# A two-layer graph network: a new setup stage, window sums in pieces of 32 columns, and the cross product moved into the sums

### What does this kernel compute?

```python
# layer 0: x1s, x1v are two linear maps of x, each scaled by a number per node
weight = silu(edge_length_embedded @ W_fc1) @ W_fc2          # w0 w1 w2 w3
gs, gv = x1s[edge_src], x1v[edge_src]
mid0a, mid0b = w0 * gs * e_s, w3 * einsum('euc,ec->eu', gv, e_v) / SQRT3
mid1a = w1[:, :, None] * gs[:, :, None] * e_v[:, None, :]
mid1b = w2[:, :, None] * gv * e_s[:, :, None]
agg = segment_sum(edge_feat, edge_dst) / 4                   # then maps l2, l3 and a sum with x
x = layernorm(x + layer0(x))
# layer 1: the same, with 64 edge inputs, and one more term
m_v3 = w5[:, :, None] * cross(ev, e1[:, None, :]) / sqrt(2)  # agg_s: 96, agg_v: 128 x 3
agg_s, agg_v = segment_sum(mid_s, edge_dst), segment_sum(mid_v, edge_dst)
pre = self_part + agg @ lin2;  x = layernorm(x + gated(pre))
```

### Which lines change?

- Setup: all node inputs are loaded at the start in five pieces, the 50 node tiles use six PSUM banks, ScalarE takes the scaling of the weights, and VectorE's work on destinations is put between node tiles. The scan becomes one product with a triangular matrix. The relative destinations and the first indices stay in SBUF for the edge stages. GpSimd zeroes `sums` in eight pieces.
- Sums: every product has 32 stationary columns and one of four groups of 32 output rows. A tile of 128 edges has 10 products in layer 0 (7 before) and 16 in layer 1 (9 before).
- Cross product: layer 1 makes two message blocks, w5 times the row's vectors and its negative, and TensorE multiplies them by the scaled matches of the other two components; three VectorE operations of 384 elements go and one comes. The row of `table1` shrinks from 224 to 160 numbers.
- Weights of layer 1: four products with 64 rows and 256 columns instead of two with 128 rows and 480 columns.
- Node stages: the output weights are no longer laid out with zeros; layer 1 has products of 32, 32, 32 and 96 columns instead of 192, 64, 128 and 96. Four planes of `sums` are zeroed between the layers instead of three.
- A destination beyond its window is handled tile by tile.

```diff
 # setup_phase
+        CHUNKS = (0, 2, 6, 14, 30, NT)
+        UNIT, RING = 5, 4
+        PIECES = 8
+        x_v, x_s = sb("s_xv", [V3, NPAD]), sb("s_xs", [S, NPAD])
-        ps_node = [ctx.enter_context(nc.psum_tensor(f"s_psn{i}", [P, 512], F32)) for i in range(2)]
+        ps_node = [ctx.enter_context(nc.psum_tensor(f"s_psn{b}", [P, 512], F32)) for b in range(6)]
...
-            nc.gpsimd.memset(sums[:, :, :], 0.0)
+            for c in range(PIECES):
+                nc.gpsimd.memset(sums[:, :, c * step:(c + 1) * step], 0.0)
...
+            def project(n):
+                if n in CHUNKS:
+                    pe.wait_ge(x_in[CHUNKS.index(n)], 32)
+                at_least(pe, h_ready, n - 5)
...
+            between = {11: lowest, 15: highest, 17: spans, 20: totals, 22: lambda: partial(0), 24: lambda: partial(1),
+                       26: lambda: partial(2), 33: table_entries, 37: relative}
+            for n in range(NT):
+                add_c(n)
+                if n in between:
+                    between[n]()
 # edge_phase, TensorE
-                    c0, n = u * layer.tiles_per_product * WPITCH, w[f"fc2_{L}"].shape[1]
-                    last = nc.tensor.matmul(ps_w[j % 2][:, c0:c0 + n], hidden[j % 2][:, u * P:(u + 1) * P], w[f"fc2_{L}"][:, :],
-                                            start=True, stop=True)
+                    for h in range(layer.tiles_per_product):
+                        c0, k = (u + 2 * h) * WPITCH, fc2.shape[0] // layer.tiles_per_product
+                        last = nc.tensor.matmul(ps_w[j % 2][:, c0:c0 + n], hidden[j % 2][k * h:k * h + k, u * P:(u + 1) * P],
+                                                fc2[k * h:k * h + k, :], start=True, stop=True)
...
-                for t in range(TPG):
-                    product(t, slice(0, 64), 0, 64, 0, n=3, first=True, end=(L == 0))
-                    product(t, slice(64, 128), 2, 0, 3, first=True)
-                    product(t, slice(64, 128), 0, 128, 3)
-                    if L == 1:
-                        product(t, slice(0, 64), 3, 320, 4, end=True)
-                        product(t, slice(64, 128), 3, 384, 4)
-                for t in range(TPG):
-                    product(t, slice(64, 96), 1, 192, 3, end=True)
-                    for c in range(3):
-                        last = product(t, slice(96, 128), 1, 224 + V * c, c, end=(c == 2))
+            def tile_sums(out, m, m5, opens, closes):
+                def product(g, c0, f, which, n=1, first=False, end=False):
+                    return nc.tensor.matmul(out[32 * g:32 * g + 32, c0:c0 + n, :], m[:, f:f + 32],
+                                            m5[:, which:which + n, :], start=first and opens, stop=end and closes)
+                product(0, 0, 64, 0, n=3, first=True)
+                product(1, 0, 96, 0, n=3, first=True)
+                product(2, 0, 128, 3, first=True)
+                product(3, 3, 224, 0, first=True)
+                if L == 0:
+                    product(2, 1, 160, 3)
+                    product(3, 3, 256, 1)
+                    product(0, 3, 0, 3, end=True)
+                    product(1, 3, 32, 3, end=True)
+                    product(2, 2, 192, 3, end=True)
+                    return product(3, 3, 288, 2, end=True)
+                product(2, 1, 160, 3)
+                product(3, 0, 352, 2)
+                product(0, 3, 0, 3, end=True)
+                product(1, 3, 32, 3, end=True)
+                product(2, 2, 320, 1)
+                product(3, 0, 480, 1)
+                product(2, 2, 448, 0)
+                product(3, 1, 384, 0)
+                product(2, 3, 256, 1)
+                product(3, 1, 416, 2)
+                product(2, 3, 288, 2, end=True)
+                return product(3, 2, 192, 3, end=True)
 # edge_phase, VectorE
-                    nc.vector.tensor_tensor(comps(cross_a), e3(3), comps(r[:, :, 96:192]), ALU.mult)
-                    nc.vector.tensor_tensor(comps(cross_b[:, :, :]), e3(2), comps(r[:, :, 128:224]), ALU.mult).then_inc(crossed, 1)
...
-                    nc.vector.tensor_tensor(m[:, :, 320:416], cross_a, cross_b[:, :, :], ALU.subtract).then_inc(subtracted, 1)
...
-                    last = nc.vector.tensor_tensor(comps(m[:, :, 320:416]), w_v(192), comps(m[:, :, 320:416]), ALU.mult)
+                    nc.vector.tensor_tensor(comps(m[:, :, 320:416]), w_v(192), comps(r[:, :, 64:160]), ALU.mult)
+                    last = nc.vector.tensor_tensor(comps(m[:, :, 416:512]), w_v(224), comps(r[:, :, 64:160]), ALU.mult)
 # layer0_nodes_phase, GpSimd
-            nc.gpsimd.memset(sums[:, 0:3, :], 0.0)
+            nc.gpsimd.memset(sums[:, :, :], 0.0)
 # layer1_nodes_phase, TensorE
-                nc.tensor.matmul(o[:, 0:O1], staged[b][:, 1, :], w["out1"][:, 0:192], start=True, stop=False)
-                nc.tensor.matmul(o[:, 0:64], staged[b][:, 0, :], w["out1"][:, 192:256], start=False, stop=False)
-                nc.tensor.matmul(o[:, 64:O1], staged[b][:, 2, :], w["out1"][:, 256:384], start=False, stop=False)
-                nc.tensor.matmul(o[:, 0:V3], staged[b][:, 3, :], w["out1"][:, 384:480], start=False, stop=True).then_inc(out_mm, 1)
+                for c in range(3):
+                    at = V if c == 2 else 0
+                    nc.tensor.matmul(o[:, V * c:V * c + V], staged[b][:, c, :], w["out1"][:, at:at + V], start=True, stop=True)
+                nc.tensor.matmul(o[:, V3:O1], staged[b][:, 3, :], w["out1"][:, 2 * V:2 * V + S1], start=True, stop=True).then_inc(out_mm, 1)
```

More of the change, by code:

```diff
@@ L127, in setup_phase @@
-        lo_row, extra_row, before_row = (sb(n, [1, G], I32) for n in ("lo_row", "extra_row", "before_row"))
-        scan = [sb(f"scan{i}", [1, G]) for i in range(2)]
+        CHUNKS = (0, 2, 6, 14, 30, NT)
+        STORES = (0, 5, 10, 15, 20, 25, 30, 35, 40, 45, 48, NT)
+        UNIT, RING = 5, 4
+        PIECES = 8
+        x_v, x_s = sb("s_xv", [V3, NPAD]), sb("s_xs", [S, NPAD])
+        l2, l3 = sb("s_l2", [MID, 4, P]), sb("s_l3", [MID, S + V])
+        dst_by_group = sb("dst_by_group", [GP, GQ, GE], I32)
@@ L129, in setup_phase @@
+        lo_f, hi_f, span_f, extra_f, part_sum = (sb(n, [GP, GQ]) for n in ("lo_f", "hi_f", "span_f", "extra_f", "part_sum"))
+        total = sb("total", [GP, 1])
+        span_i, lo_i = sb("span_i", [GP, GQ], I32), sb("lo_i", [GP, GQ], I32)
+        entries = sb("entries", [GP, GQ, TAB], I32)
+        earlier = sb("earlier", [GP, GP])
         lo_all = sb("lo_all", [P, G], I32)
-        lo_all_f = sb("lo_all_f", [P, G])
         dst_tile = sb("dst_tile_i", [P, T], I32)
-        dst_rel = sb("dst_rel_new", [P, T])
@@ L141, in setup_phase @@
[L141 to L148, removed]
+        part_a = [sb(f"part_a{b}", [P, D]) for b in range(4)]
+        h0 = sb("h0", [P, RING * UNIT, D])
@@ new lines, in setup_phase @@
+        ps_out = ctx.enter_context(nc.psum_tensor("ps_out", [P, 512], F32))
+        ps_before = ctx.enter_context(nc.psum_tensor("ps_before", [P, 512], F32))
+        ps_node = [ctx.enter_context(nc.psum_tensor(f"s_psn{b}", [P, 512], F32)) for b in range(6)]
+        node_in, attr_in, weights_in, l_in = (sem(n) for n in ("node_in", "attr_in", "weights_in", "l_in"))
+        x_in = [sem(f"s_x_in{c}") for c in range(len(CHUNKS) - 1)]
+        dst_in, dtile_in, index_in = sem("dst_in"), sem("dtile_in"), sem("s_index_in")
@@ new lines, in setup_phase @@
+        pool_made, out0_done, out0_scaled, scaled = (sem(n) for n in ("pool_made", "out0_done", "out0_scaled", "scaled"))
+        low, grp, totalled, counted = (sem(n) for n in ("low", "grp", "totalled", "counted"))
+        lo_out, lo_in, tab_out, tab_in = (sem(n) for n in ("lo_out", "lo_in", "tab_out", "tab_in"))
+        node_mm, part_ready, h_ready = (sem(n) for n in ("s_node_mm", "s_part_ready", "s_h_ready"))
+        h_out = [sem(f"s_h_out{r}") for r in range(RING)]
+        rel_made, made = sem("rel_made"), sem("made")
@@ L186, in _ @@
[L186 to L189, removed]
+            for q in range(2):
+                sp.dma_start(w["index"][q][:, :], d["src"][:, 2 * TPG * q:2 * TPG * (q + 1)]).then_inc(index_in, 16)
+            for c in range(len(STORES) - 1):
+                store(c)
+                if STORES[c + 1] == 15:
+                    sp.wait_ge(low, 2)
+                    sp.dma_start(d["lo_dram"].rearrange("(p q) -> p q", q=GQ), lo_i[:, :]).then_inc(lo_out, 16)
+                if STORES[c + 1] == 20:
+                    sp.wait_ge(lo_out, 16)
+                    sp.dma_start(lo_all[:, :], d["lo_dram"].rearrange("(a g) -> a g", a=1).broadcast_to([P, G])).then_inc(lo_in, 16)
+                if STORES[c + 1] == 40:
+                    sp.wait_ge(grp, 12)
+                    sp.dma_start(d["tab_dram"].rearrange("(p q) c -> p q c", q=GQ), entries[:, :, :]).then_inc(tab_out, 16)
+                if STORES[c + 1] == 45:
+                    sp.wait_ge(tab_out, 16)
```

(169 more changed lines are left out.)

269 lines of the change are left out of this document (98 added, 171 removed).

### Where does the old version spend its time?

The page is one execution under the profiler, slowest core; times in us unless marked ns, Lnnn a source line. Parts: engine busy times, 40 slices in busy tenths (PEclk is TensorE's granted clock), DMA queues, the critical chain, the costliest instruction groups (busy, mean ns, idle before and its releaser), DMA issues. The chain is left out here.

```text
span 4458.2 us, 166762 instructions
## 1 busy us (share of the span) xinstructions
PE 4048.7 (91%) x58000; PEld 3054.8 (69%) x58001; DVE 2846.2 (64%) x7746; ACT 2966.4 (67%) x12216; POOL 3060.1 (69%) x3215
## 2 busy tenths in 40 slices
PE   7888888888888888887989999999999999999987
PEld 4677777777777777776656766666666666666666
DVE  4544444444444444444667888888888788888878
ACT  1566666666666666665337877777777777777753
POOL 2577777777777777776017777777777777777751
PEclk9999999999999999999879999999999999999995
DMA  4233332333233333333334444444444444444443
GB/s 107 71 72 73 72 72 72 72 72 73 72 72 72 72 72 72 72 73 69 102 98 129 121 120 120 122 121 120 120 120 120 120 120 122 122 120 120 120 100 94
DMA packets 356348, 430.11 MB, mean 96 GB/s; under 512 B 203298, under 2 KB 248648, under 8 KB 356112
## 3 DMA queue, kind: packets, MB, share of 16 engines
q0 software_dynamic: 156288, 329.79, 28.9%
q1 hardware_dynamic: 199618, 98.11, 8.3%
q10 hardware_dynamic: 400, 1.68, 0.1%
HBM read 405.56 MB, written 23.74 MB: 96 GB/s over the span
## 5 line engine op out<-in xcount | busy, mean ns | idle before, releaser
L415 POOL DMA_INDIRECT e_rows<-scratch_table,e_index x3136 | 2973.3, 948 | 1010.6 <-issue 934.9
L438 ACT ACTIVATE e_match<-e_match,e_attr 128x40 f32<-128x40 f32 x10976 | 2481.4, 315 | 194.6 <-DMA e_attr<-in_edge_attr 189.1
L470 PEld LDWEIGHTS e_sum<-e_match,e_msg 128*64 128x64 f32 (+1 forms) x50176 | 1712.6, 124 | 706.2 <-DVE e_msg L629 245.3
L470 PE MATMUL e_sum<-e_match,e_msg 128*64 128x40 f32 (+2 forms) x50176 | 1844.7, 223 | 255.3 <-DVE e_msg L626 200.0
L461 PE MATMUL e_w<-k_fc,e_hidden 100*128 100x192 f32 (+1 forms) x4704 | 1274.4, 407 | 0.0
L618 DVE TENSOR_TENSOR e_msg<-e_w,e_rows 128x512 f32<-128x512 f32 x784 | 538.4, 687 | 1017.3 <-DMA e_rows<-scratch_table,e_index 992.9
L461 PEld LDWEIGHTS e_w<-k_fc,e_hidden 100*128 100x128 f32 (+1 forms) x4704 | 832.0, 190 | 385.4 <-issue 364.8
L431 ACT ACTIVATE e_hidden<-e_h 100x512 f32<-100x512 f32 (+1 forms) x784 | 384.3, 490 | 909.8 <-PE e_h L450 903.6
L450 PE MATMUL e_h<-e_inputs,k_fc 128*100 128x512 f32 (+1 forms) x1568 | 708.7, 534 | 57.7 <-DMA e_inputs<-in_inputs 27.0
L608 DVE TENSOR_TENSOR e_misc<-e_misc,e_rows 128x384 f32<-128x384 f32 x392 | 222.0, 566 | 353.9 <-DMA e_rows<-scratch_table,e_index 353.8
L626 DVE TENSOR_TENSOR e_msg<-e_w,e_rows 128x384 f32<-128x384 f32 x784 | 429.7, 548 | 0.0
(11 more groups left out here) (122 smaller groups left out, 1461.3 us busy)
## 6 DMA issues: line engine op xcount, KB each, us to landing
e_rows<-scratch_table,e_index POOLq DMA_INDIRECT x3136
e_inputs<-in_inputs SPq DMA_DIRECT2D x196, 256.0 KB
e_attr<-in_edge_attr SPq DMA_DIRECT2D x392, 24.0 KB, 1.8
e_inputs<-in_inputs SPq DMA_DIRECT2D x196, 40.0 KB
e_index<-in_src SPq DMA_DIRECT2D x392, 4.0 KB
scratch_self<-m_h SPq DMA_DIRECT2D x10, 480.0 KB, 4.9
f_self<-scratch_self POOLq DMA_DIRECT2D x10, 480.0 KB, 5.2
m_xrow<-in_x POOLq DMA_DIRECT2D x10, 400.0 KB, 5.0
```

What stands on the lines that cost most here:

```text
L415: pool.indirect_dma_start(out=rows[j][:, t, :], out_offset=None, in_=table_dram, in_offset=bass.IndirectOffsetOnAxis(ap=index[q][:, c:c + ...
L438: last = nc.scalar.activation(match[j][:, t, c, :], match[j][:, t, 4, :], ACT.Copy, scale=attr[q][:, e0 + t, e:e + 1])
L470: return nc.tensor.matmul(out[rows, c0:c0 + n, :], m[:, t, f:f + rows.stop - rows.start], m5[:, t, which:which + n, :], start=(first and t ...
```

### How long did it take before?

| what | value |
|---|---|
| time, median of 3 runs | 4463.54 us (4462.0 to 4464.35) |
| time of the profiled execution | 4460.24 us |
| its span | 4458.2 us |
| PE, PEld busy | 4048.7 us (91%), 3054.8 us (69%) |
| DVE busy | 2846.2 us (64%) |
| ACT busy | 2966.4 us (67%) |
| POOL busy | 3060.1 us (69%) |
| indirect gathers, POOL L415 | 3136, 948 ns each |
| sum products, PE L470 | 50176 instructions |

### What happened to the run time?

The edit cost 0.97% of the run time.

The changed kernel takes 4504.66 us (median of 6 runs, 4504.27 to 4509.72) against 4463.45 us before (4459.2 to 4464.35): a ratio of 1.0097, 95% interval 1.0084 to 1.011. The median is higher by 41 us.

The account below looks back on a forecast made before the run. The prediction took GpSimd's gathers to bound both edge stages, 1960 us a layer; savings of 42, 17 and 5 us, less 5.4 us for zeroing, made 59 us together and 4404 us, range 4365 to 4560 us.

Parts of the forecast that it names:

- 42 us saved in setup: Setup: node tiles of 1.67 us start near 8 us, first gather near 96 instead of 137.8 us, saving 42 us.
- 17 us in layer 1's nodes: Layer 1's node stage: narrower output products were to save some 17 us.
- 5 us of a wait: The wait for the destinations: 5 us were to be saved.
- 5.4 us for a longer zeroing: Zeroing of `sums` between the layers: four planes instead of three were to cost 5.4 us more.
- case for "slower": Layer 1's edges: sum instructions keep about 31 ns, a group takes 5.5 us, 4600 us total; slower side's chance 0.33.
- the 21 to 27 ns that the forecast needed: Layer 1's edges: 128 sum instructions at 21 to 27 ns each keep a group within 5.0 us; slightly likelier than not.
- The edges are paced by GpSimd's gathers: Both edge stages: gathers set 5.0 us per group, 1960 us a layer; faster VectorE work there gains nothing.

### Why was the prediction wrong?

**The main cause.** The change replaced the output products of layer 0's node stage (320, 128 and 192 columns) by four that stream half as many columns (64, 64, 64 and 128). With them TensorE was granted 1.2 GHz throughout the stage instead of 2.4 GHz for most of it, a tile of 128 nodes took 5.83 instead of 3.38 us, and the stage 270.5 instead of 188.6 us. Four products of these sizes put alone into the kernel before, in place of its three, cost 85 us (4537.6 against 4453.0 us on one chip; that kernel leaves out the proper weights for these products, so its layer 0 is not the reference's). Two products of 192 and 128 columns per tile that nobody reads, added to the changed kernel, brought the granted clock back to 1.00 for most of the stage, the stage down to 193.4 us and the kernel to 4417.7 us, 0.9943 times the time before; two of its ten runs took 4457 and 4458 us. Two added products of 16 columns left the clock at 0.50 (4538.7 us, one run).

**What failed.** The forecast of 4404 us was a sum of 42 us saved in setup, 17 us in layer 1's nodes and 5 us of a wait, less 5.4 us for a longer zeroing. It had no term at all for the tiles of layer 0's node stage, and so put at nothing, without a reason, what the narrower products do there; TensorE's clock did not occur in it. This stage cost 82 us more. All other stretches together gave 36 us back (39.5 less 0.5, 2.6, 0.1 and 0.2); taken from the time before, 4463.45 us, that gives an estimate of about 4427 us for the change without this loss.

**The way to the slower side was named wrongly.** The prediction's case for "slower" was that TensorE would become the pace of layer 1's edges, if its 128 sum instructions kept 31 ns each; it gave the slower side a chance of a third and carried the range up to 4560 us for it. This did not happen. That 4504.66 us lies inside the range of 4365 to 4560 us is luck: the range was widened for another stage and another cause. The sums of one group in layer 1 after, by source line:

```profile
L495 PE MATMUL e_sum<-e_match,e_msg x128: 196/202/291, 3003.6 to 3005.6; 128*32 128x40 f32 x112, 128*32 128x120 f32 x16
```

128 instructions start within 2.0 us, 16 ns apart. In the kernel before, 72 of them started within 2.4 us, 34 ns apart, with 64 and 32 stationary columns. Products in four different groups of 32 columns overlap better than the 21 to 27 ns that the forecast needed for the edges to keep their length, and the sums of a group became shorter although there are more of them. The Trainium skill, TensorEngine Tiling (Array Packing), Key Properties, says that different tiles can execute LdWeights and Matmul in parallel; the trace agrees, with these 16 ns. The Trainium skill, TensorE: Matmul & The Clock Gate, Part 1, says that "Start-to-start never drops below ≈25 ns however small N is"; the products in alternating column groups here started 16 ns apart, and for them the measurement decides.

**What was right.** The edges are paced by GpSimd's gathers, one every 1.25 us: the two edge stages changed by 0.5 and 0.1 us while VectorE's busy time in layer 1's fell by a quarter (1590.7 to 1200.1 us). Setup was forecast to save 42 us by tiles of 1.67 us that start near 8 us, with a first gather near 96 us; it came at 98.35 us instead of 137.80, 39.5 us saved. Zeroing four planes takes 21.56 instead of 16.19 us, 5.4 us more as forecast; 2.8 us of it came back between the zeroing and the first gather (24.1 us before, 21.3 us after). The gather waited there for a load of indices (`e_index<-in_src`) before, and no longer does.

**Two smaller terms failed.** The 17 us forecast for layer 1's nodes, from narrower output products there, did not come: that stage took 138.7 us before and 138.9 us after. VectorE sets its pace after the change. Its timeline in the kernel after, one tile from its first operation to the first of the next:

```profile
4410.41 0.42 DVE L959 SCALAR_TENSOR_TENSOR f_pre<-f_ps,k_attr,f_self 128x192 f32<-128x192 f32 x1
...
4412.73 0.42 DVE L959 SCALAR_TENSOR_TENSOR f_pre<-f_ps,k_attr,f_self 128x192 f32<-128x192 f32 x1
```

The nine steps of a tile follow one another with gaps of at most 0.16 us, 2.32 us a tile, while TensorE's products of a tile take 2.0 us. TensorE did not gain much either: at the granted 0.50 its three products of 32 columns take 1.3 us,

```profile
4411.89 1.48 PE L948 MATMUL f_ps<-k_out,f_staged 128*128 128x32 f32 x6 [0.37 <-ACT f_staged L913]
4413.18 0.72 PE L949 MATMUL f_ps<-k_out,f_staged 128*128 128x96 f32 x2
```

which is 0.43 us each (4411.89 to 4413.18), for a sixth of the columns of a product that took 0.80 us before (also at 0.50). The 5 us forecast for the wait on the destinations did not come either. In the kernel before it was VectorE that waited 5.00 us for them,

```profile
142.09 0.56 DVE L537 TENSOR_TENSOR e_match<-e_misc,e_dst_rel 128x160 f32<-128x160 f32 x2 [5.00 <-DMA e_dst_rel<-scratch_dst_rel]
```

while the gathers had begun at 137.80 us and went on every 1.25 to 1.33 us.

### What carries over to other kernels?

When a change makes TensorE's products smaller in a stage that it paces, look at the granted clock of that stage before and after, and price the stage at both levels: here the tile with half the columns in its output products took 5.83 us at the low level, where the old one took 6.25 us at the low and 3.38 us at the high level. By work alone the change is a gain; with the level lost it is 2.45 us more per tile, because everything else on TensorE slowed down as well. A row that says 100% busy does not tell that the clock is high. Short products in different groups of 32 stationary columns overlap well and can be many, but in an edge stage that GpSimd paces this buys nothing, and narrower products in a node stage that TensorE paces lost twice what setup had gained (82 against 39.5 us).

### What did the runs show of the hardware?

- A stage in which TensorE is busy 40.00 of 40.00 us can stay at the granted 0.50 for 270 us. The Trainium skill, TensorE: Matmul & The Clock Gate, Part 1, says that the clock gate is set by how busy the PE has been recently; the profile's busy share does not show that difference, since it reads 40.00 of 40.00 in the kernel that was held at 0.50 and in the one that ran at 1.00.
- Added work can shorten a stage: two unread products of 192 and 128 columns per tile took the stage from 270.5 to 193.4 us, two of 16 columns made it 311.8 us.
- A burst of 48 instructions over 13.45 us ahead of the stage's loop raised the clock, and after three more tiles it was low again (the two instructions of a tile's first product took 0.49 us in the first, 0.98 us in the fourth).
- The granted clock also moves within a stage of like tiles: in the kernel before it was 1.00 from 2200 to 2240 us and 0.57 from 2280 to 2300 us, with tiles of 3.38 and 6.25 us.
- The granted clock of the record can mislead at the start of a program. The stretch from 20 to 40 us of the kernel after is printed with 1.00, yet its node tiles go at the low pace. TensorE's timeline there:

```profile
24.18 1.01 PE L256 MATMUL s_psn<-k_node_v,s_xv 96*128 96x192 f32 x2
25.11 0.79 PE L257 MATMUL s_psn<-k_node_s,s_xs 64*128 64x128 f32 x2
25.84 1.01 PE L256 MATMUL s_psn<-k_node_v,s_xv 96*128 96x192 f32 x2
```

This pair of products takes 1.66 us (24.18 to 25.84), just as the same shapes do at the granted 0.50 (2200.58 to 2202.24), where they take 0.94 us at the granted 1.00 (2203.53 to 2204.47 in the kernel before). By these lengths setup runs at the low level in the changed kernel, and in the kernel before too, where the first product of its tile also takes 1.01 us. Whether setup could run at the high clock, and what that would save, was not tried.
